# Layer 2 of a graph network: one 390-column product per step, sums over 16 steps

**Trace summary.** One profiled execution on the slowest core, in us unless ns is written; L12 is line 12 of the kernel. 1 busy time (PEld: TensorE's weight loads), 2 busy tenths in 40 slices (PEclk: granted clock), 3 DMA queues, 4 the chain that ended last, 5 costly groups with the idle time before them and its releaser, 6 DMA issues. The chain is left out here.

```text
span 13285.0 us, 186692 instructions
## 1 busy us (share of the span) xinstructions
PE 8489.7 (64%) x54271; PEld 7196.6 (54%) x54272; DVE 6223.0 (47%) x14430; ACT 2608.9 (20%) x4392; POOL 5217.8 (39%) x5263
## 2 busy tenths in 40 slices
PE   0033333333566477777777399999994777777776
PEld 0033333333566455555555377777773677777775
DVE  8822222222577655555555433333334555555555
ACT  4011111111455411111111222222221000000000
POOL 0056666666100166666666200000001556555553
PEclk5566666666788788888888688898986555555555
DMA  3133444444444344444444400000001223222325
GB/s 129 33 123 125 128 129 126 126 125 127 122 111 111 103 117 122 122 119 119 123 122 116 83 0 0 0 0 0 0 0 39 75 79 84 80 80 79 82 81 81
DMA packets 1150293, 1136.01 MB, mean 86 GB/s; under 512 B 239303, under 2 KB 959752, under 8 KB 1149917
## 3 DMA queue, kind: packets, MB, share of 16 engines
q1 hardware_dynamic: 948414, 666.81, 17.3%
q0 software_dynamic: 195712, 465.13, 13.3%
q10 hardware_dynamic: 6048, 2.84, 0.1%
HBM read 730.77 MB, written 403.50 MB: 85 GB/s over the span
## 5 line engine op out<-in xcount | busy, mean ns | idle before, releaser
L1028 POOL DMA_INDIRECT buf<-node_rows,buf x1728 | 1713.3, 991 | 1219.8 <-issue 1019.6
L1522 POOL DMA_INDIRECT buf<-node_rows_ln,buf x1728 | 1755.8, 1016 | 1066.7 <-DVE buf L1649 579.1
L694 POOL DMA_INDIRECT edge_rows_by_src<-buf x1728 | 1690.4, 978 | 1099.2 <-ACT buf L704 575.1
L738 PE MATMUL psum<-buf 128*128 x3456 | 701.5, 368 | 1771.3 <-ACT buf L713 1250.9
L738 PEld LDWEIGHTS psum<-buf 128*128 128x128 f32 x3456 | 633.1, 274 | 1826.9 <-issue 1825.4
L2025 PE MATMUL psum<-parts,buf 128*128 x13536 | 1339.1, 245 | 0.0
L2025 PEld LDWEIGHTS psum<-parts,buf 128*128 128x128 bf16 x13536 | 1168.9, 110 | 254.0
L2013 PE MATMUL psum<-buf 128*128 128x128 bf16 x4520 | 1182.1, 421 | 90.5 <-DVE buf L2040 52.1
L2413 PE MATMUL psum<-buf 128*128 128x132 f32 x3456 | 887.8, 410 | 477.1 <-issue 463.9
L2413 PEld LDWEIGHTS psum<-buf 128*128 128x128 f32 x3456 | 765.9, 307 | 577.6 <-issue 576.7
L2175 POOL IOTA buf<- 49x1 f32 x1 | 0.1, 124 | 2569.9 <-POOLq L821 2569.9
(11 more groups left out here) (427 smaller groups left out, 13493.3 us busy)
## 6 DMA issues: line engine op xcount, KB each, us to landing
buf<-edge_rows_by_src SPq DMA_DIRECT2D x114, 1056.0 KB, 5.7
buf<-edge_rows_by_src SPq DMA_DIRECT2D x110, 1024.0 KB
buf<-in_edge_attr SPq DMA_DIRECT2D x864, 128.0 KB
running_weighted_sums<-buf SPq DMA_DIRECT2D x108, 544.0 KB
buf<-loc_rows_by_src SPq DMA_DIRECT2D x110, 512.0 KB
buf<-loc_rows_by_dst SPq DMA_DIRECT2D x110, 512.0 KB
running_sums<-buf SPq DMA_DIRECT2D x108, 512.0 KB
edge_rows_by_src<-buf SPq DMA_DIRECT2D x139, 260.0 KB
```

What stands on the lines that cost most here:

```text
L694: nc.gpsimd.indirect_dma_start(rows, bass.IndirectOffsetOnAxis(ap=at[:, h, t:t + 1], axis=0), st[:, h, t, :], None).then_inc(scattered[h], 16)
L738: last = nc.tensor.matmul(psX[:, g % 2, t // 2, (t % 2) * WT:(t % 2 + 1) * WT], ohT[:, g % 2, t * P:(t + 1) * P], flat(tab[:, bass.ds(bloc ...
L1028: nc.gpsimd.indirect_dma_start(rows[:, t, 0:used], None, table, bass.IndirectOffsetOnAxis(ap=stage[:, t:t + 1], axis=0)).then_inc(sem, 16)
L1522: nc.gpsimd.indirect_dma_start(xn[:, j, t, :], None, table1, bass.IndirectOffsetOnAxis(ap=stage[:, j // 4, at:at + 1], axis=0)).then_inc(g ...
```

**Starting point.**

| what | value |
|---|---|
| median of three runs | 13308.24 us |
| the profiled execution, time / span | 13286.79 us / 13285.0 us |
| busy share of the span: TensorE products, VectorE, ScalarE, GpSimd | 64%, 47%, 20%, 39% |
| apply products of layer 2 (L2025): first and last start | 7638.7 and 10043.9 us |
| granted TensorE clock over the whole span | 0.714 of 2.4 GHz |

**Task.**

```python
h = jnp.maximum(_layernorm(x, axis=-1), 0.0)
x = x + _L2_gnn_ref(h, edge_index, L2_gnn_Wl, L2_gnn_bl, L2_gnn_Wr, L2_gnn_br)
...
agg_sum = jax.ops.segment_sum(x[nbr], tgt, num_segments=n)
deg = jax.ops.segment_sum(jnp.ones((edge_index.shape[1],), x.dtype), tgt, num_segments=n)
agg = agg_sum / jnp.maximum(deg, 1.0)[:, None]
out = jax.nn.relu(x @ Wl + bl + agg @ Wr + br)
norm = jnp.linalg.norm(out, axis=1, keepdims=True) + 1e-06
return out / norm
```

**Modification.** Each part of the features gets 130 columns, and the three lie side by side, so that a step has one product of 390 columns in place of three of 130, 128 and 128. The PSUM sum runs over 16 steps in place of 8; then VectorE folds the three parts with a reduction (390 to 130 columns) and adds the result to `agg`. Steps of one block are padded to whole groups of 16, so the loop makes 4896 steps in place of 4512: 153 iterations of 32. The target one-hots stay interleaved over the 16 steps of a unit; the source one-hots are laid out whole, one step after the other. The lists of steps are gathered in 40 rows instead of 36.

```diff
-IG = 8
-NMEET = 4512
-NJ = 4608
-JR = NJ // P
+IG = 16
+NMEET = 4896
+JR = 40
+NJ = JR * P
 TPP = NTX // P
-XW = 3 * D + 2
+XW = D + 2
...
-                with nc.sbuf_tensor([P, NB, XW], BF16) as parts:
+                with nc.sbuf_tensor([P, NB, 3, XW], BF16) as parts:
...
-    KG = 6
+    KG = 10
...
-    U, UNITS = 2 * IG, 2
+    U, H = IG, IG // 2
     with es:
-        iota = sb([P, P, U], BF16)
-        hot_dst, hot_src = sb([P, 2, P, U], BF16), sb([P, 2, P, U], BF16)
-        meets = sb([P, 2, IG, P], BF16)
+        iota, columns, sums = sb([P, P, U], BF16), sb([P, P], BF16), sb([P, 2, XW])
+        hot_dst, hot_src = sb([P, 2, P, U], BF16), sb([P, 2, U, P], BF16)
+        meets = sb([P, 2, H, P], BF16)
...
-                        last = nc.tensor.matmul(psM[:, h % 2, k, :], hot_dst[:, (h // 2) % 2, :, at], hot_src[:, (h // 2) % 2, :, at], start=True, stop=True)
+                        last = nc.tensor.matmul(psM[:, h % 2, k, :], hot_dst[:, b, :, at], hot_src[:, b, at, :], start=True, stop=True)
...
-                    pe.wait_ge(added, g + 1)
-                    for k in range(IG):
-                        rows = flat(parts[:, bass.ds(blocks[k], 1), :])
-                        for a, (lo, n) in enumerate(((0, D + 2), (D + 2, D), (2 * D + 2, D))):
-                            last = nc.tensor.matmul(psO[:, h % 2, 0:n], meets[:, h % 2, k, :], rows[:, lo:lo + n], start=(k == 0 and a == 0), stop=(k == IG - 1 and a == 2))
+                    if h % 2 == 0:
+                        pe.wait_ge(joined, u + 1)
+                    for k in range(H):
+                        last = nc.tensor.matmul(psO[:, (h // 2) % 2, 0:3 * XW], meets[:, h % 2, k, :], parts[:, bass.ds(blocks[k], 1), :, :].rearrange("p b w d -> p (b w d)"),
+                                                start=(h % 2 == 0 and k == 0), stop=(h % 2 == 1 and k == H - 1))
...
+                def hot_of(b, at):
+                    nc.vector.tensor_tensor(hot_dst[:, b], iota[:], bc(ends_of[:, 0, at].unsqueeze(1), [P, P, U]), ALU.is_equal)
+                    nc.vector.tensor_tensor(hot_src[:, b], bc(columns[:].unsqueeze(1), [P, U, P]), bc(ends_of[:, 1, at].unsqueeze(2), [P, U, P]), ALU.is_equal).then_inc(hot, 1)
...
-                    for h in range(2 * UNITS):
-                        g = 2 * UNITS * i + h
-                        if h % 2 == 0:
-                            u = UNITS * i + h // 2
-                            dve.wait_ge(built, 2 * u)
-                            hot_of(u + 1, (h // 2 + 1) % 2, bass.ds(UNITS * U * i + U * (h // 2 + 1), U))
-                        add(g, h, blocks[h])
+                    for h in range(2):
+                        u = 2 * i + h
+                        dve.wait_ge(built, 2 * u)
+                        hot_of((h + 1) % 2, bass.ds(2 * U * i + U * (h + 1), U))
+                        dve.wait_ge(summed, 2 * u + 4)
+                        nc.vector.tensor_reduce(sums[:, h, :], psO[:, h, 0:3 * XW].rearrange("p (w d) -> p d w", w=3), AX.X, ALU.add).then_inc(joined, 1)
+                        dve.wait_ge(joined, u + 3)
+                        dve.wait_ge(added, u + 2)
+                        a = flat(agg[:, bass.ds(blocks[h], 1), 0:D + 1])
+                        nc.vector.tensor_tensor(a, a, sums[:, h, 0:D + 1], ALU.add).then_inc(added, 1)
```

More of the change, by code:

```diff
@@ L44 @@
 BY_PAIR = 2 * P + 1
-IG = 8
-NMEET = 4512
-NJ = 4608
-JR = NJ // P
+IG = 16
+NMEET = 4896
+JR = 40
+NJ = JR * P
 TPP = NTX // P
-XW = 3 * D + 2
-assert NMEET % (4 * IG) == 0 and NMEET >= NTX + (NB - 1) * NB + (IG - 1) * NB and NJ >= NMEET + 2 * IG and NTX % P == 0 and QC * 2 == TPP
+XW = D + 2
+assert NMEET % (2 * IG) == 0 and NMEET >= NTX + (NB - 1) * NB + (IG - 1) * NB and NJ >= NMEET + IG and NTX % P == 0 and QC * 2 == TPP
 LN_EPS = 1e-5
@@ L1938, in l2_nodes @@
     f = tab[:, :, 0:D]
-    high, middle, low = (parts[:, :, k:k + D] for k in (0, D + 2, 2 * D + 2))
+    high, middle, low = (parts[:, :, k, 0:D] for k in range(3))
     with es:
@@ L1963, in _ @@
                 dve.sem_inc(stats, 1)
-                nc.vector.memset(parts[:, :, D:D + 1], 1.0)
-                nc.vector.memset(parts[:, :, D + 1:D + 2], 0.0)
+                ch.link(nc.vector.memset(parts[:, :, :, D:XW], 0.0))
+                nc.vector.memset(parts[:, :, 0, D:D + 1], 1.0)
                 for g, (first, count) in enumerate(GROUPS):
@@ L1985, in l2_edges @@
     agg = c["agg"]
-    U, UNITS = 2 * IG, 2
+    U, H = IG, IG // 2
     with es:
-        iota = sb([P, P, U], BF16)
-        hot_dst, hot_src = sb([P, 2, P, U], BF16), sb([P, 2, P, U], BF16)
-        meets = sb([P, 2, IG, P], BF16)
-        psM = es.enter_context(nc.psum_tensor(fresh("psum"), [P, 2, IG, P], F32))
+        iota, columns, sums = sb([P, P, U], BF16), sb([P, P], BF16), sb([P, 2, XW])
+        hot_dst, hot_src = sb([P, 2, P, U], BF16), sb([P, 2, U, P], BF16)
+        meets = sb([P, 2, H, P], BF16)
+        psM = es.enter_context(nc.psum_tensor(fresh("psum"), [P, 2, H, P], F32))
         psO = es.enter_context(nc.psum_tensor(fresh("psum"), [P, 2, 512], F32))
-        numbered, hot, built, moved, summed, added = (sem() for _ in range(6))
+        numbered, hot, built, moved, summed, joined, added = (sem() for _ in range(7))
         with nc.Block() as block:
@@ L1997, in _ @@
                 act.sem_inc(moved, 2)
-                with act.Fori(0, NMEET // (UNITS * U)) as i:
-                    for h in range(2 * UNITS):
-                        g = 2 * UNITS * i + h
+                with act.Fori(0, NMEET // (2 * U)) as i:
+                    for h in range(4):
+                        g = 4 * i + h
                         act.wait_ge(built, g + 1)
@@ L2010, in build, with apply @@
                     pe.wait_ge(moved, g + 1)
-                    for k in range(IG):
-                        at = IG * (h % 2) + k
-                        last = nc.tensor.matmul(psM[:, h % 2, k, :], hot_dst[:, (h // 2) % 2, :, at], hot_src[:, (h // 2) % 2, :, at], start=True, stop=True)
+                    b = (h // 2) % 2
+                    for k in range(H):
+                        at = H * (h % 2) + k
+                        last = nc.tensor.matmul(psM[:, h % 2, k, :], hot_dst[:, b, :, at], hot_src[:, b, at, :], start=True, stop=True)
                     last.then_inc(built, 1)
-                def apply(g, h, i):
+                def apply(g, h, u, i):
                     blocks = nc.values_load_multi_w_load_instructions(
-                        dst_blk[0:1, bass.ds(2 * UNITS * IG * i + IG * h, IG)], engines=[ENG.PE], min_val=0, max_val=NB - 1,
+                        dst_blk[0:1, bass.ds(2 * U * i + H * h, H)], engines=[ENG.PE], min_val=0, max_val=NB - 1,
                         skip_runtime_bounds_check_because=BLOCK_RANGE)[1]
                     pe.wait_ge(moved, g + 3)
-                    pe.wait_ge(added, g + 1)
-                    for k in range(IG):
-                        rows = flat(parts[:, bass.ds(blocks[k], 1), :])
-                        for a, (lo, n) in enumerate(((0, D + 2), (D + 2, D), (2 * D + 2, D))):
-                            last = nc.tensor.matmul(psO[:, h % 2, 0:n], meets[:, h % 2, k, :], rows[:, lo:lo + n], start=(k == 0 and a == 0), stop=(k == IG - 1 and a == 2))
+                    if h % 2 == 0:
+                        pe.wait_ge(joined, u + 1)
+                    for k in range(H):
+                        last = nc.tensor.matmul(psO[:, (h // 2) % 2, 0:3 * XW], meets[:, h % 2, k, :], parts[:, bass.ds(blocks[k], 1), :, :].rearrange("p b w d -> p (b w d)"),
+                                                start=(h % 2 == 0 and k == 0), stop=(h % 2 == 1 and k == H - 1))
                     last.then_inc(summed, 1)
@@ L2029, in _ @@
                 build(0, 0, 0)
[L2030 to L2034, removed]
+                with pe.Fori(0, NMEET // (2 * U)) as i:
+                    for h in range(4):
+                        g = 4 * i + h
+                        build(g + 1, h + 1, 2 * i + (h + 1) // 2)
+                        apply(g, h, 2 * i + h // 2, i)
@@ L2049, in _ @@
                 dve.sem_inc(added, 1)
+                dve.sem_inc(joined, 2)
                 nc.vector.memset(agg[:], 0.0).then_inc(added, 1)
+                nc.vector.tensor_copy(columns[:], c["iota"][:])
                 nc.vector.tensor_copy(iota[:], bc(c["iota"][:].unsqueeze(2), [P, P, U])).then_inc(numbered, 1)
                 dve.wait_ge(numbered, 1)
-                hot_of(0, 0, slice(0, U))
-                with dve.Fori(0, NMEET // (UNITS * U)) as i:
+                hot_of(0, slice(0, U))
@@ L2055, in _ @@
+                with dve.Fori(0, NMEET // (2 * U)) as i:
                     blocks = nc.values_load_multi_w_load_instructions(
-                        src_blk[0:1, bass.ds(2 * UNITS * i, 2 * UNITS)], engines=[ENG.DVE], min_val=0, max_val=NB - 1,
+                        src_blk[0:1, bass.ds(2 * i, 2)], engines=[ENG.DVE], min_val=0, max_val=NB - 1,
```

(9 more changed lines are left out.)

**Predicted.** It took TensorE as the bound before; after, a cycle of VectorE 4.7, half a unit of TensorE 2.5 and handovers 0.5 us, 8.45 with the clock. 306 units take 2586 us, 180 more: 13480 us, range 13200 to 13750.

**After the run.** The edit cost 0.88% of the run time.

The changed kernel takes 13417.06 us (median of eight runs, 13407.1 to 13431.13) against 13302.66 us for the kernel before (eight runs): ratio 1.0088, 95% interval 1.0077 to 1.0099. It is slower by 0.9%.

What follows compares the result with a forecast made beforehand.

Steps and rivals of the forecast that it cites:

- The bound moves from TensorE to a ring through VectorE, and the whole gets slower: Layer 2's loop: VectorE and half of TensorE's work alternate, 8.45 us a unit; 13480 us in all, slower at chance 0.65.
- The source comparison falls back from 1.22 to 2.29 us: VectorE in layer 2's loop: second operand constant along the inner axis, so the comparison takes 2.29 us, not 1.22.
- VectorE takes 4.7 us of a unit: Layer 2's loop: comparisons, fold 0.56 us, add 0.29 and idle time 0.35 make VectorE need 4.7 us a unit.
- Half a unit of TensorE and the handovers, 3.0 us at the full clock: Layer 2's loop: TensorE work not overlapped with VectorE, 2.5 us a unit, plus handovers between engines, 0.5 us.
- The clock adds about 0.75 us, half of the way to 1.2 GHz: TensorE in layer 2's loop: 1.2 GHz costs some 1.5 us more per half unit; 8.45 us taken, between the two.
- 306 units of 8.45 us: Layer 2's whole loop after the change: 306 units, 2586 us, 180 us more than before.
- The other side: fast comparison and full clock, 6.6 us a unit: Layer 2's loop: source comparison stays 1.22 us, clock full, 6.6 us a unit, 12920 us in all; faster at chance 0.28.

**Why the prediction was right, and which of its terms were off.**

A unit is 16 steps. For each step TensorE makes a 128x128 matrix (build) and multiplies it with the block's features (apply); for each unit VectorE compares the one-hots, folds the sums of the three parts into one (the fold) and adds it to the block's rows.

The main cause of the measured 0.9%: the change made TensorE's work short, but a unit of 16 steps became a ring in which VectorE and half of TensorE's work take turns (fold, add, two comparisons, 8 builds, 8 applies, next fold), at 8.20 us against 8.53 before, and the loop got 24 more units (306 for 282) by padding. 282 units at 0.33 us less are 94 us gained; 24 units at 8.20 us are 197 us lost; together the 103 us by which the loop grew, of the 115 us between the two profiled executions. That the order of work makes the ring is shown by the run in which VectorE made the comparisons one unit earlier, ahead of the fold, with the same work: the loop took 1465.9 us instead of 2507.9, and the kernel 0.9276 of the time before.

- *The bound moves from TensorE to a ring through VectorE, and the whole gets slower.* Right. TensorE's busy time in products fell by 795 us, its wait for the source comparison rose to 855.2 us, and VectorE waited 1018.5 us for applies. The forecast was 13480 us; 13417.06 were measured.
- *The source comparison falls back from 1.22 to 2.29 us, since its second operand stays constant along the inner axis.* Right: 2285 ns. With that operand read at step one it took 1218 ns, all else equal. The row that the forecast took this from had an operand of 32-bit numbers too, so it was weaker evidence than it looked. The Trainium skill's page "VectorE: DVE Perf Modes", section "Mode 2×_1P — pack two bf16 into one 32-bit read", asks for 16-bit elements and a step of one for two results a cycle; this pair of runs agrees with it, and shows that a step of zero doesn't do.
- *VectorE takes 4.7 us of a unit.* Close: everything but the fold's wait for the applies was 4.87 us (8.20 less 3.33), 4.25 of it work; the idle time was 0.62 us, where the forecast had 0.35. The fold was forecast at 0.56 us and took 565 ns. The forecast doesn't say how it scaled: in proportion, 252 ns for 96 inputs would be 1.02 us for 390; 0.56 comes out if each further input costs 1.04 ns, which is the slope between the instruction of 2289 ns for 2048 elements and the one of 291 ns for 129.
- *Half a unit of TensorE and the handovers, 3.0 us at the full clock.* Too long by 0.4 us: in the changed kernel with 12 extra products a unit, which kept TensorE at 2.4 GHz, the fold waited 2.57 us. A build was put at 150 ns; at the full clock 8 took 0.73 us, some 90 ns each, against 261 before. Only the moving one of its two operands was laid out whole, which saved some 170 ns; what the other, still interleaved, costs was not tried.
- *The clock adds about 0.75 us, half of the way to 1.2 GHz.* Right in size: the run with the extra products was 0.75 us a unit faster than the changed kernel. That half of the way was the right share is luck, as no row was behind it. The full way, 1.5 us, was well sized: in the changed kernel's trace an apply starts 167 ns after the one before at 2.4 GHz and 321 ns at 1.2, a build 69 and 107 ns, together 1.54 us for 8 of each. What the forecast read from the trace, that a gap of 0.3 us comes with a lower clock, does not hold by itself: with the extra products gaps of 0.9 us stood in a stretch that kept 1.00, and with the comparisons moved ahead TensorE was idle 13% of the loop (1270.70 of 1467 us busy) at 1.00. The kernel before was idle under 2% at 0.89, with slow interleaved builds in half of its time; why it didn't keep the full clock stays open.
- *306 units of 8.45 us.* They took 8.20 us, 0.25 less: VectorE 0.17 over its term, TensorE and the handovers 0.43 under theirs, the clock on its term. That is 78 us less in all and explains why the time came out below the forecast; the part ahead of the loop took 20 us more, partly against it.
- *The other side: fast comparison and full clock, 6.6 us a unit.* With only the source comparison's second operand read at step one the kernel took 12790.83 us, 6.82 us a unit at a clock of 0.91. The mechanism was well sized, but the changed kernel doesn't have it.

Undone alone, the layout of the source one-hots turns the sign: with them interleaved again and the one product of 390 columns kept, the kernel took 0.9945 of the time before (loop 2342.0 us). By the loops, that layout costs 166 us in the order of work that the change has, though it shortens the builds from 1284.1 to 516.9 us of TensorE's time. In the other order, with the comparisons ahead of the fold, the loop is bound by VectorE, whose longest instruction is that comparison (703.6 us); whether the interleaved layout would be still better there was not tried.

**What to carry to other kernels.**

When an engine is relieved, add up the longest ring of waits that goes from engine to engine and back, not each engine's work: here neither VectorE (4.25 us busy) nor TensorE (5.3) filled a unit of 8.2 us. In an engine that works in program order, put the work that feeds the next unit ahead of the work that waits for this unit's end; with the two buffers already there that made the loop 1.7 times as fast. Count the padding too: larger groups added 8.5% to the steps, which was enough to decide the sign.

**What the runs showed of the hardware that was not expected.**

- Extra products into an unread PSUM bank, issued where TensorE waits for the comparisons, made the changed kernel faster: 3672 of them, 662.2 us of TensorE's time by the profile, kept the clock at 1.00 and shortened the loop by 231 us.
- In the changed kernel the clock level and the work were out of step: of some 830 us that the loop spent at 1.2 GHz, only 30 lay in the 886 us in which TensorE idled. In one unit of 9.14 us the clock fell 2 us into an idle stretch of 3 us, and the builds and applies that all waited for ran at 1.2 GHz; in other units it fell later or not at all. The mean of 0.83 over the loop hides that. The Trainium skill's page "TensorE: Matmul & The Clock Gate", Part 1, says that the clock has two levels, set by how busy TensorE has been shortly before. The two levels are in the trace, and the fall in the idle stretch agrees; but the kernel before, idle under 2% of its loop with a mean of 0.89, shows that idle time alone doesn't set the level.
- A build whose moving side steps over 16 elements costs 261 ns (2.09 us for 8, with the end of the last), and one whose moving side lies whole some 90 ns at the full clock, with the weights interleaved in both. The slow kind took no longer at the lower clock: with the source one-hots interleaved again, one started 240 ns after the other at 2.4 GHz and at 1.2 GHz alike, while the applies of 390 columns went from 169 to 321 ns.
